# Attention value products of a unit in two halves of 256 queries, one behind each pair of transposed scores

## What was changed

`values` takes a further argument, `half`, and multiplies only the 256 queries of that half. The first half is issued behind the second transposed score of the next unit, the second half behind the fourth. The waits stand ahead of the first half, the signal behind the second. Both halves write one PSUM bank; only the first matmuls of the first half carry the start flag.

```diff
-            def values(b, g, m, p, r):
+            def values(b, g, m, half, p, r):
+
                 n = NG * b + g
-                pe.wait_ge(exp_done, HG * J * n + HG * (m + 1))
-                if m == 0:
+                if half == 0:
+                    pe.wait_ge(exp_done, HG * J * n + HG * (m + 1))
+                if half == 0 and m == 0:
                     pe.wait_ge(ot_done, n)
                     if g == 0:
                         pe.wait_ge(v_spread, b + 1)
+                cols = slice(half * T // 2, (half + 1) * T // 2)
                 for i in range(HG):
-                    mm = pe.matmul(pv_ps[32 * i:32 * i + 32, :], v_st[:, p, m, HG * g + i], p_t[:, (HG * m + i) % NPT],
-                                   start=(m == 0), stop=(m == J - 1), tile_position=(0, 32 * i))
-                mm.then_inc(pv_mm, 1)
+                    mm = pe.matmul(pv_ps[32 * i:32 * i + 32, cols], v_st[:, p, m, HG * g + i], p_t[:, (HG * m + i) % NPT, cols],
+                                   start=(m == 0 and half == 0), stop=(m == J - 1), tile_position=(0, 32 * i),
+                                   skip_group_check=True)
+                if half == 1:
+                    mm.then_inc(pv_mm, 1)
...
                             scores_t(b, g, m, i, p)
                             if to and i % 2 == 0:
                                 scores(*to, m, i // 2, *((p, r) if g < 2 else (1 - p, r + p)))
-                            if i == 1 and m:
-                                values(b, g, m - 1, p, r)
-                            elif i == 1 and not (first and g == 0):
-                                values(*before(b, g), J - 1, p if g else 1 - p, r)
+                            if i % 2 and m:
+                                values(b, g, m - 1, i // 2, p, r)
+                            elif i % 2 and not (first and g == 0):
+                                values(*before(b, g), J - 1, i // 2, p if g else 1 - p, r)
...
-            values(B - 1, NG - 1, J - 1, 1, B // 2 - 1)
+            for half in range(2):
+                values(B - 1, NG - 1, J - 1, half, 1, B // 2 - 1)
```

## The computation

```python
def _msa(x, w_qkv, w_proj):
    b, n, d = x.shape
    qkv = (x @ w_qkv).reshape(b, n, 3, H, DK)
    q = qkv[:, :, 0].transpose(0, 2, 1, 3)
    k = qkv[:, :, 1].transpose(0, 2, 1, 3)
    v = qkv[:, :, 2].transpose(0, 2, 1, 3)
    attn = jnp.einsum('bhnd,bhmd->bhnm', q, k) * (1.0 / np.sqrt(DK))
    attn = jax.nn.softmax(attn, axis=-1)
    y = jnp.einsum('bhnm,bhmd->bhnd', attn, v)
    y = y.transpose(0, 2, 1, 3).reshape(b, n, d)
    return y @ w_proj
```

## Baseline

| what | value |
|---|---|
| median of 3 runs | 937.4 us (936.12 to 939.09) |
| the profiled execution | 932.6 us |
| its span in the trace | 930.3 us |
| TensorE matmul busy | 802.6 us (86%) |
| VectorE busy | 593.3 us (64%) |
| ScalarE busy | 458.7 us (49%) |
| GpSimd busy | 222.7 us (24%) |
| exponentials, 512 of 128x512 | 293.9 us, 595 ns each |
| row maxima, 256 of 128x1024 | 308.4 us, 1223 ns each |

### One profiled run, no edit

How to read it: one execution, slowest core, us unless ns; L and a number is a source line. 1 busy time by engine, 2 the same in 40 slices (tenths; PEclk the granted TensorE clock), 3 DMA queues, 4 the chain that set the end, 5 groups by cost and what they waited for, 6 DMA issues and landing times. The chain is left out here.

```text
span 930.3 us, 16226 instructions
## 1 busy us (share of the span) xinstructions
PE 802.6 (86%) x4589; PEld 403.6 (43%) x4590; DVE 593.3 (64%) x1161; ACT 458.7 (49%) x835; POOL 222.7 (24%) x322
## 2 busy tenths in 40 slices
PE   5989999999955599999999999999999952688881
PEld 5455565556633023333333333333333322677771
DVE  2353856676553677887877878787878328444442
ACT  2212224331313057877777777777777830333330
POOL 0112322232221100020111101020111011488873
PEclk9987999997957579999999999999999985799996
DMA  4520044323512652212221323123220100555540
GB/s 164 164 87 16 30 148 147 112 81 101 147 39 77 158 142 68 56 47 71 68 78 32 85 55 81 39 63 78 62 64 21 28 20 3 156 170 163 155 126 23
DMA packets 53296, 79.65 MB, mean 86 GB/s; under 512 B 9888, under 2 KB 32928, under 8 KB 52224
## 3 DMA queue, kind: packets, MB, share of 16 engines
q1 hardware_dynamic: 50048, 71.23, 27.5%
q0 software_dynamic: 3200, 7.87, 3.1%
HBM read 57.58 MB, written 17.43 MB: 81 GB/s over the span
## 5 line engine op out<-in xcount | busy, mean ns | idle before, releaser
L1058 DVE TENSOR_REDUCE neg_max<-s_ps 128x2 f32<-128x1024 f32 x256 | 308.4, 1223 | 78.6 <-PE s_ps L874 76.3
L1003 ACT ACTIVATE p_t<-t_ps 128x512 f32<-128x512 f32 x512 | 293.9, 595 | 94.5 <-PE t_ps L883 78.0
L883 PE MATMUL t_ps<-q_st,k_st 84*128 84x512 bf16 x512 | 196.7, 387 | 7.5 <-ACT p_t L1003 5.2
L874 PE MATMUL s_ps<-k_st,q_st 72*128 72x512 bf16 x512 | 160.6, 397 | 14.5 <-DMA k_st<-scratch_k 12.2
L894 PE MATMUL pv_ps<-p_t,v_st 128*32 128x512 f32 x1024 | 137.3, 608 | 1.3 <-ACT p_t L1003 1.0
L883 PEld LDWEIGHTS t_ps<-q_st,k_st 84*128 84x128 bf16 x512 | 49.4, 98 | 176.6 <-ACT p_t L1003 141.9
L1152 POOL TENSOR_TENSOR max_part<-neg_max,zero 128x16 bf16<-128x16 f32 x32 | 7.3, 229 | 357.5 <-DVE neg_max L1058 357.5
L305 PE MATMUL bank_a<-xt,w_tap 128*128 (+2 forms) x192 | 91.3, 636 | 0.0
L874 PEld LDWEIGHTS s_ps<-k_st,q_st 72*128 72x128 bf16 x512 | 48.4, 100 | 57.4 <-DVE neg_max L1058 16.0
L305 PEld LDWEIGHTS bank_a<-xt,w_tap 128*128 128x128 f32 x192 | 38.9, 207 | 46.4 <-issue 46.3
L1379 ACT ACTIVATE x_t<-xt_ps,ln_b,ln_w 128x128 f32<-128x128 f32 x40 | 18.3, 457 | 75.2 <-PE xt_ps L1349 75.2
(11 more groups left out here) (183 smaller groups left out, 978.2 us busy)
## 6 DMA issues: line engine op xcount, KB each, us to landing
w_k<-in_w SPq DMA_DIRECT2D x40, 256.0 KB, 2.7
q_st<-scratch_q SPq DMA_DIRECT2D x96, 96.0 KB
k_st<-scratch_k SPq DMA_DIRECT2D x96, 96.0 KB
decay_bc<-scratch_decay SPq DMA_DIRECT2D x8, 1024.0 KB, 5.6
scratch_q<-part SPq DMA_DIRECT2D x40, 128.0 KB, 1.7
cum_bc<-scratch_cum SPq DMA_DIRECT2D x16, 256.0 KB, 6.8
scratch_k<-part SPq DMA_DIRECT2D x24, 128.0 KB, 1.7
xt<-in_xt SPq DMA_DIRECT2D x8, 256.0 KB, 5.6
```

The lines of the kernel that those rows point to most:

```text
L874: mm = pe.matmul(s_ps[u][:, j % 2], q_st[0:KS, p, HG * g + i, j * P:(j + 1) * P], k_st[0:KS, p, HG * g + i], start=True, stop=True)
L883: pe.matmul(t_ps[i % 2][:], k_st[0:KM, p, HG * g + i, m * P:(m + 1) * P], q_st[0:KM, p, HG * g + i], start=True, stop=True).then_inc(st_mm, 1)
L1003: act.activation(p_t[:, (HG * m + i) % NPT], t_ps[i % 2][:], ACT.Exp, scale=SCALE).then_inc(exp_done, 1)
L1058: v.tensor_reduce(neg_max[:, g % 2, 2 * u:2 * u + 2, i], s_ps[u][:], AX_X, ALU.max, negate=True).then_inc(s_max, 1)
```

## A guess before measuring

TensorE was taken to bound the attention stage. A fixed 0.21 us more for each of 128 units gave 27 us, less perhaps 2 us at the end: 937.4 + 25 = 962 us, range 945 to 974.

## On the chip

Run time went up by 5.0%.

| | before | after |
|---|---|---|
| median us (lowest to highest) | 938.25 (936.12 to 940.22) | 995.14 (981.03 to 1019.11) |
| the profiled execution, us | 932.6 | 988.28 |
| its span, us | 930.3 | 985.9 |
| mean granted clock in it | 0.91 | 0.879 |
| first score to last transposed score, us | 311.6 to 752.2: 440.6 | 320.7 to 807.8: 487.1 |

The ratio after to before is 1.0496, with a 95% interval of 1.0443 to 1.0549. The four executions of the changed kernel go with their clock: 981.0 us at 0.883, 988.3 at 0.879, 1002.0 at 0.862, 1019.1 at 0.848.

The account below looks back on a forecast made before the run.

Parts of the forecast that it names:

- What bounds the stage: Attention stage, 420 to 660 us: TensorE busy 118 of every 120 us, so work added to its stream goes nearly undiminished into time.
- The fixed part of a group of value products: Each value-product group on TensorE: starting, filling and changing back cost about 0.21 us, paid once more per unit, 27 us over 128.
- smoothing ScalarE's supply: Attention stage: TensorE's matmuls wait for exponentials only 2.7 us in 240 us, so steadier supply has almost nothing to win.
- The sum as a whole: Whole kernel: 937.4 + 25 = 962 us, from 27 us added cost less perhaps 2 us in the last two head groups.
- the pricing of the whole stage at full clock: Attention stage: 0.21 us per unit, from full-clock timings, applied to all 128 units, with no term for clock changes or stops.
- The direction: Whole kernel: slower by over 0.3%, chance 0.87; within 0.3%, 0.07; faster by over 0.3%, 0.06.

## Review

### Why the prediction was wrong

**What bounds the stage: right.** TensorE was said to set the pace, with what is added to its stream going into the time. It is busy in 117 to 120 of every 120 us between 420 and 780 us of the changed kernel, and every part of the loss below is TensorE's.

**The fixed part of a group of value products, 0.21 us more per unit: right.** The trace shows 0.24 us (1.08 to 1.32 us from score to score). With the two halves back to back the kernel took 936.3 us, a ratio of 1.003, so the doubled matmuls and weight loads are free and the cost is the second way into the value products and back. It is not their type: in the kernel before four f32 transposes on the whole array cost nothing to enter or leave, and four bf16 products of only 12 columns cost about 0.2 us. So it goes with passing between the full array and a few columns of it. The Trainium skill, TensorEngine Tiling (Array Packing), section Key Properties, says that changing the tiling mode drains TensorE; the 0.24 us here agree with that.

**That smoothing ScalarE's supply has almost nothing to win: somewhat wrong.** It rested on a busy share of 98.6% and on 2.7 us of waits in 240 us. A wait of 0.21 us between two transposed scores of neighbouring units was hidden in one busy row of 0.81 us, since the modelled ends of matmuls cover short gaps. The split removes it. The net cost at full clock was 0.14 to 0.17 us a unit, 18 to 22 us for 128 units, where the sum had 25 us.

**The sum as a whole: wrong, by a term it did not have.** The step that failed is the pricing of the whole stage at full clock, which put a change in the clock, and stops of TensorE's program, at nothing; it was read from 420 to 660 us of the kernel before, where both hold. The measured loss of the profiled execution is 55.6 us, 46.5 of them in the attention stage:

| part of the 46.5 us | us | how it is found |
|---|---|---|
| split halves at full clock | 18 | 0.14 us x 128; 15.6 us measured for 112 units |
| two stops at the loop's jumps back | 5.3 | 2.4 + 2.9 us in the trace |
| half clock, 60 us longer than before | 28 | 27 us at the start, 20 and 13 us after the stops, at 0.46 us lost in each |
| sum | 51 | measured: 46.5 |

The stages of the other kernels give the same parts by differences. Splitting seven of the eight sequences, written out, added 15.6 us; splitting the first one too added 13.5 us, about 2 of them for its own products and the rest for the late rise; keeping the loop added 17.4 us, 5.3 of them the stops and the rest the clock behind them. By this the clock has 23 us, so the sum of the table is too high by its clock term.

**The main cause is TensorE's clock staying at 1.2 GHz, 23 to 28 us of the 46.5.** While the clock is at half, the split order keeps it there. In the changed kernel TensorE was busy without a break and yet at half clock for 33 us at the start of the stage and for 20 and 13 us after two stops. With the loop written out and the halves split it was 33 us at the start; with the halves split in the first sequence alone, 57 us. Where the halves were together or not split, the clock was back within 4 to 8 us of unbroken work in each of nine cases seen: five at the start of the stage, two right behind stops of 2.9 us, and two behind waits of 1.24 us for an exponential. With the halves together in the first sequence and split only later, the clock rose in time and stayed up, and the stage took 456.2 us instead of 469.7; the median of that kernel, 956.4 us, lies inside the range that had been forecast.

What in the split order does it stays open; no run took that apart. One thing can be seen: all five slow rises came within 3 us of the start of a set of four transposes of 128x128 f32, while other such sets went by without one. The granted clock of the four executions of the changed kernel (0.883 to 0.848, for 981 to 1019 us) says that how long the clock stays down differs from one execution to the next, and its times spread over 38 us where the four of the kernel before beside it spread over 4. With the halves split in the first sequence alone three of four executions took 981 to 983 us where the profiled one took 956, and with the halves split in all but the first one took 980 us where the profiled one took 946; these left no trace, so where their clock stayed down is not known.

**The stops.** Splitting adds 8 matmuls and 8 weight loads as recorded to each unit, 512 instructions to a pass of TensorE's loop, which now has 1760 matmuls and weight loads between the two stops, and 1993 recorded instructions with the register work and the branch, against 1481 before. With the same number of instructions in the pass but the halves together the stops were there (2.87 and 2.86 us); with the loop written out they were gone in both orders; with the pass of the old length they had not been there. The queue that carries instructions moved 43 packets, 0.70 MB, with the longer loop in either order, more than the 37 when that program was written out; before the change it moved 19, fewer than the 29 of its written-out version. So the passes of the longer loop were fetched anew and those of the shorter one were not. The Trainium skill, Runtime: NRT & Kernel Launch, section Instruction fetch mechanics, gives TensorE an instruction memory of 2048 instructions, filled in blocks of 256, and says that a taken branch to a target outside the two pages that are held waits for a fetch. This trace agrees in the stops, in where they are and in the queue's packets. It does not bear out the two pages, since the pass of 1481 recorded instructions did not stop; the new pass lies just under 2048 as recorded, so where the limit is stays open. By themselves the stops are cheap: the kernel with stops and the halves together took 941.1 us against 936.3 without the loop, and its stage was 3.4 us longer. They matter because the clock fell within 1.1 us of the end of each of the four seen, and the split order then holds it down.

**What is left.** 9.1 us of the 55.6 arise before the attention stage, which began at 320.7 us in place of 311.6. The change does not touch that part, and in the other kernels the stage began between 304.1 and 313.8 us at the same code ahead of it. It goes with the clock: ahead of the stage the changed kernel's profiled execution was at half clock for 85 us, the kernel before for 75, and the one that began at 304.1 us for 65. At 0.46 us each, 10 us more at half are an estimated 5 of the 9 us; the rest, and why the clock fell more often there, no run explains.

**The range and the chances.** The direction, given a chance of 0.87, was right, and the range of 945 to 974 us missed 995.1 us. The trace of the kernel before had no row that said the clock would stay down, but it had the clock itself at 0.50 up to 339 us, in the stage whose order was to be changed; a term for that, or a range open upward to cover it, was called for.

### What to carry to other kernels

A group of matmuls on column strips of the array pays for going in and coming back, 0.24 us here each time, so keep it whole and put it in one place. Read the granted clock of every stretch before believing a sum of durations, and ask of a new order not only what it takes at full clock but also whether the clock gets up under it: here 23 to 28 us hung on that, more than on the 18 us of the change's own work. Count the instructions of a looped body on the engine that bounds the time before adding to it, and look for waits with no releaser at the jump back.

### What the runs showed of the hardware that was not expected

- TensorE without a break in the records can stay at half clock for 13 to 57 us, in one order of the work, and leave it within 4 to 8 us in another with the same matmuls.
- A stop of 2.9 us at a jump back was followed by half clock for under 4 us with the halves together, and a stop of 2.4 or 2.9 us by half clock for 20 or 13 us from its end, where the order of the work behind it was the split one.
- Doubling the matmuls and weight loads of a group from 8 to 16 as recorded, at half the columns each, left its length at 1.00 us from the first product to the next score (490.83 to 491.83 us with the halves together; 565.02 to 566.02 us before).
- A wait of 1.24 us for an exponential was followed by a fall of the clock for 3.4 us in two executions, while ten others of 1.2 to 1.5 us, in these and other kernels, passed without one.
- The program loop of 1481 recorded instructions turned without a stop, and the one of 1993 stopped for 2.4 to 2.9 us at each jump back.
